# A fused two-layer transformer kernel: the opening reordered (x loaded first, weight pieces later, convolution evictions with channels innermost, one memset moved)

**Profiler page.** The page is one execution under the profiler, slowest core; times in us unless marked ns, Lnnn a source line. Parts: engine busy times, 40 slices in busy tenths (PEclk is TensorE's granted clock), DMA queues, the critical chain, the costliest instruction groups (busy, mean ns, idle before and its releaser), DMA issues.

```text
span 641.7 us, 13476 instructions
## 1 busy us (share of the span) xinstructions
PE 603.3 (94%) x5512; PEld 506.1 (79%) x5512; DVE 381.2 (59%) x672; ACT 341.8 (53%) x860; POOL 208.0 (32%) x218
## 2 busy tenths in 40 slices
PE   4688999999999999999999999999999989899996
PEld 1567888888888888888877878888787868678875
DVE  3589788777876565785765244171424566574543
ACT  2495687767785544553345454454544445456430
POOL 0566343444426503651234040140403233331000
PEclk9588999999999999999999999999999989999989
DMA  8551000000000148355002020111200010200023
GB/s 278 187 229 44 2 2 3 3 2 3 1 2 3 59 131 241 114 180 164 1 2 67 2 98 2 34 56 46 75 25 0 2 34 2 87 12 1 1 67 131
DMA packets 13676, 38.35 MB, mean 60 GB/s; under 512 B 2320, under 2 KB 3856, under 8 KB 13008
## 3 DMA queue, kind: packets, MB, share of 16 engines
q1 hardware_dynamic: 13376, 36.46, 17.8%
q10 hardware_dynamic: 240, 1.05, 0.6%
HBM read 36.39 MB, written 1.11 MB: 58 GB/s over the span
## 4 chain that ended last, share of the span: by engine, by line
PE 76%; DVE 10%; ACT 5%; DMA 3%; issue 2%; SPq 1%; POOL 1%; DVEq 0%; ACTq 0%
PE ps L1471 18%; PE ps L1473 17%; PE ps L1472 17%; PE ps L1589 8%; PE ps L1774 4%; PE ps L1548 2%; DMA xT<-in_x_T 2%; ACT hid L683 2%; PE ps L1762 1%; PE ps L1578 1%; PE ps L1566 1%; PE ps L1500 1%; PE ps L1959 1%; DVE strm_lo L1309 1%; SPq L444 1%
## 5 line engine op out<-in xcount | busy, mean ns | idle before, releaser
L516 POOL TENSOR_TENSOR w_lo<-raw_w,w_hi 128x1024 fp32r<-128x1024 f32 x24 | 58.5, 2457 | 160.7 <-ACT w_hi L652 138.0
L1309 DVE SCALAR_TENSOR_TENSOR strm_lo<-ps,col,strm_hi 128x512 fp32r<-128x512 f32 x32 | 23.9, 751 | 103.1 <-ACT strm_hi L909 102.1
L1471 PE MATMUL ps<-w_hi,act_hi 128*128 128x512 f32 x160 | 66.0, 412 | 5.4 <-DVE act_lo L1061 2.7
L891 ACT ACTIVATE work<-ps,col 128x512 f32<-128x512 f32 x64 | 44.0, 689 | 45.7 <-PE ps L1473 45.6
L1471 PE MATMUL ps<-act_hi,w_hi 128*128 128x512 f32 x160 | 64.3, 402 | 2.0 <-ACT work L891 0.9
L1472 PE MATMUL ps<-w_lo,act_hi 128*128 128x512 f32 x160 | 63.5, 397 | 0.0
L1473 PE MATMUL ps<-w_hi,act_lo 128*128 128x512 f32 x160 | 63.4, 396 | 0.0
L1473 PE MATMUL ps<-act_hi,w_lo 128*128 128x512 f32 x160 | 62.9, 393 | 0.0
L1472 PE MATMUL ps<-act_lo,w_hi 128*128 128x512 f32 x160 | 62.8, 393 | 0.0
L1589 PE MATMUL ps<-raw_w,xT 128*128 128x256 f32 x256 | 61.3, 380 | 0.0
L1589 PEld LDWEIGHTS ps<-raw_w,xT 128*128 128x128 f32 x256 | 46.3, 190 | 5.3
(11 more groups left out here) (197 smaller groups left out, 1447.3 us busy)
## 6 DMA issues: line engine op xcount, KB each, us to landing
raw_w<-in_w_attn SPq DMA_DIRECT2D x20, 512.0 KB, 4.1
raw_s<-in_w_moe SPq DMA_DIRECT2D x11, 384.0 KB, 6.2
work<-comb_dram SPq DMA_DIRECT2D x21, 128.0 KB, 2.9
raw_w<-in_w_qkv SPq DMA_DIRECT2D x4, 512.0 KB, 12.2
raw_w<-in_w_o SPq DMA_DIRECT2D x1, 2048.0 KB, 7.8
work<-comb_dram SPq DMA_DIRECT2D x8, 256.0 KB, 5.7
raw_s<-in_w_ffn SPq DMA_DIRECT2D x8, 256.0 KB, 2.7
bd<-in_w_ada SPq DMA_DIRECT2D x1, 1536.0 KB, 6.4
```

What stands on the lines that cost most here:

```text
L516: G.tensor_tensor(flat(w_lo[:, slot]), raw, flat(f32(w_hi[:, slot])), ALU.subtract).then_inc(s_piece_lo, 1)
L891: A(dst[:, h * BANK:(h + 1) * BANK], src, ACT.Identity, bias=c_(b, 4 * j + h)).then_inc(s_q1_copied, 1)
L1309: V.scalar_tensor_tensor(flat(strm_lo[:, n % SS]), ps[:, 4 + n % 2, :], c_("bv", 4 * UNITS[u][0] + h), flat(f32(strm_hi[:, n % SS])), ALU. ...
L1471: mm(dst, ah, bh, start=start and i == 0, stop=False, **flags)
```

**Old kernel.**

- median of 3 runs: 646.57 us
- profiled execution, its own time: 643.56 us
- its span in the trace: 641.7 us
- mean granted TensorE clock: 0.975
- busy: PE, PEld, DVE, ACT, POOL: 94%, 79%, 59%, 53%, 32%
- chain that ended last, by engine: PE 76%, DVE 10%, ACT 5%, DMA 3%, issue 2%
- first slice of 16 us: PE, DVE, ACT, POOL busy; PE clock; DMA: 0.4, 0.3, 0.2, 0.0; 0.9; 278 GB/s
- third slice (32 to 48 us): PE clock: 0.8

**Reference program.**

```python
x = x + _L0_ffn_ref(_L0_cond_ref(x, cond_2048[:, None, :], L0_cond_b), ...)   # layer 0
x = x + _L1_ffn_ref(_L1_cond_ref(x, cond_2048, ...), ...)                     # layer 1

# _L0_cond_ref: depthwise causal conv1d, then + b
y = conv_general_dilated(x, w, window_strides=(1,), padding=[(K - 1, 0)], feature_group_count=D)
# _L0_ffn_ref
h = rmsnorm(hidden, attn_norm_w)
q = (h @ q_w.T).reshape(B, S, Hq, hd)        # k and v alike, Hq = 16, Hkv = 4, hd = 128
q = apply_rope(rmsnorm(q, q_norm_w).transpose(0, 2, 1, 3), cos, sin)
scores = einsum('bhqd,bhkd->bhqk', q, k) * scale     # causal softmax, times v, times o_w, + hidden
# then: top-2 mixture of 8 experts; layer 1: adaLN attention and MLP, LoRA experts (top 1)
```

**Modification.** All of it lies in the opening, but for the memset. x is loaded first on ScalarE's queue, ahead of the condition windows, and the six weight pieces wait on the sync queue until the windows have landed. ScalarE converts all six pieces before the first convolution eviction (before: three before it, three between the two rounds of evictions). The evictions read and write the same elements, with the channel index innermost in place of the tile index. ScalarE copies the second projection result before it squares the first. The memset of `bd` on GpSimd goes from the middle of tile 0's statistics to the end of the attention stage. TensorE gets 12 and 6 filler transposes around the first `turn_y`, and `turn_y(1)` comes after all five turns of q and k.

```diff
@@ conv_out
-            src = ps[SEQ * q:SEQ * (q + 1), 4:8, :].rearrange("p e (i t b) -> p e i t b", i=SEQ // 2, b=BT)
-            dst = hid[rows].rearrange("p t (e s i c) -> p s c e i t", e=4, s=PAIR, c=2)
-            return dst[:, s, c, :, :, tiles], src[:, :, :, tiles, b]
+            src = ps[SEQ * q:SEQ * (q + 1), 4:8, :].rearrange("p e (i t b) -> p e t i b", i=SEQ // 2, b=BT)
+            dst = hid[rows].rearrange("p t (e s i c) -> p s c e t i", e=4, s=PAIR, c=2)
+            return dst[:, s, c, :, tiles], src[:, :, tiles, :, b]
@@ sync
-            sp.dma_start(xT[:], x_T).then_inc(ld_x, 16)
+            sp.wait_ge(ld_shifts, 16 * (BT + 1))
             for i in range(NPROJ):
@@ gpsimd, in the loop over tiles of stats0
-                if t == 0:
-                    pool.wait_ge(s_ada_mm, 1)
-                    G.memset(bd[:], 0.0).then_inc(s_bd_zero, 1)
@@ gpsimd, ahead of the mixture of experts
             h2_lo(EARLY)
+            pool.wait_ge(s_ada_mm, 1)
+            G.memset(bd[:], 0.0).then_inc(s_bd_zero, 1)
@@ scalar
+            act.dma_start(xT[:], x_T).then_inc(ld_x, 16)
             for g in range(BT - 1):
@@ take_proj
-                A(raw[:, k, :], src, ACT.Copy).then_inc(s_raw_ready, 1)
+                if t >= 1 or k != 1:
+                    A(raw[:, k, :], src, ACT.Copy).then_inc(s_raw_ready, 1)
+                if k == 0 and t == 0:
+                    act.wait_ge(s_proj0, 2)
+                    A(raw[:, 1, :], ps[:, 1, :], ACT.Copy).then_inc(s_raw_ready, 1)
@@ take_qkT
-                    if k == 3 and t + 1 < TILES:
+                    if k == (3 if t >= 1 else 4) and t + 1 < TILES:
                         take_y(t + 1)
@@ scalar, opening
-            for i in range(3):
+            for i in range(NPROJ):
                 piece0_hi(i)
             act.wait_ge(ld_cols, 16)
             act.wait_ge(s_conv_mm, 1)
             take_conv(Y_FIRST)
             take_y(0)
             square_y(0)
-            for i in range(3, NPROJ):
-                piece0_hi(i)
             take_conv(Y_REST)
@@ tensor
+            keep_warm(12, 0)
             turn_y(0)
+            keep_warm(6, 0)
@@
-                        turn_qk(0, range(QK - 1))
+                        turn_qk(0, range(QK))
                         turn_y(1)
-                        turn_qk(0, (QK - 1,))
```

**Forecast.** The opening's chain of waits delays tile 1's projection, after which TensorE runs nearly gapless. Rope 7.4 us earlier plus 1.5 us behind it make 8.9 us less: forecast 638 us, range 634 to 642.5.

**Effect.** Change in run time: -0.94%.

The changed kernel took 639.03 us (median of 9 runs, 633.99 to 641.78), the kernel before 646.57 us (9 runs, 643.39 to 647.81). The ratio is 0.9906, 95% interval 0.9879 to 0.9934, which is 6.1 us less; the two medians as they stand differ by 7.5 us.

The account below looks back on a forecast made before the run.

Parts of the forecast that it names:

- The frame: From tile 1's projection on, TensorE runs nearly gapless; time given back before its start at 57.07 us reaches the end one to one.
- First step: Opening loads: x ahead of the condition windows starts the convolution 3.7 us earlier and the first eviction about 2.8 us earlier.
- Second step: Convolution evictions: channels innermost saves about 0.9 and 2.5 us by round; 2.83 us of conversions between rounds leave ScalarE.
- If the new eviction order were worth nothing, 6 would remain: Opening: without any benefit from the new eviction order, 6 us of the 8.9 us forecast gain would still remain.
- Third step: Between rope and tile 1's projection: `ada` operations drop from 3.37 to about 0.2 us, `turn_y(1)` comes later; 1.5 us less.
- The rival: Opening: held-back pieces land near 27 us, ScalarE evicts 4 us later, projections stay at half clock; 649 us, chance 0.03 slower.

**Why the prediction was right, and where it was not.**

The main cause of the measured 6.1 us is the order of elements in the convolution's evictions: put alone into the kernel before, it gave a ratio of 0.9926 (640.62 us, 4.8 us less), and taken out of the changed kernel, it took the whole gain away (646.46 us, ratio 1.0001). What all the rest adds on top of it, 0.9906 against 0.9926, is not resolved, as the intervals overlap. The prediction, 638 us with a range of 634 to 642.5, held the measured 639.03 us, but its steps were right only in part, and it is luck that a first eviction 3.5 us later than forecast was offset: 2.2 us of it by a shorter way from there to rope, 0.6 by the memset and the turn.

**The frame held.** It said that what the opening gives back ahead of tile 1's projection reaches the end one to one. In the profiles that projection starts at 48.94 us in place of 57.07, 8.1 us earlier, and the spans differ by 8.4 us (633.3 against 641.7). The remainder of the span was 584.6 us before and 584.4 after. In the other profiles it was 581.7 to 587.9 us, by how often the clock fell there, so a single profile shows the one to one only within a few us.

**First step, x loaded first: failed.** It said that x and the condition windows land earlier, the convolution starts 3.7 us earlier and the first eviction 2.8 us earlier. Measured: the convolution started at 15.98 us (15.90 before) and ScalarE's first eviction at 25.05 us (24.34 before), 0.7 us later. Two parts of it were wrong. The windows were to land near 10.5 us, from 2.3 MB at 278 GB/s; the last piece of them landed at 12.2, as before (12.3). From 1.6 to 12.2 us the loads moved 2.39 MB, 226 GB/s in the mean; the 278 GB/s was the mean of the first 16 us, in which the weight pieces had moved at 410 GB/s from 14 us on. And the step left out what waits for which load. x did land early, 5.8 us after its issue and not 10.4. But the constants now took longer than x:
```profile
xT<-in_x_T ACTq DMA_DIRECT2D x1, 1024.0 KB, 5.8
...
cst<-in_consts SPq DMA_DIRECT2D x1, 212.0 KB, 9.9
```
(the changed kernel's loads, us to landing; before, the constants took 5.1 us.) Both VectorE and TensorE wait for the constants ahead of any other load, and the transposes of x began at 12.16 us as before (12.15). With the 212 KB of constants put ahead of x on the same queue, they landed in 3.0 us, the windows at 11.4 us, the convolution started at 12.86 us and VectorE's first eviction came 3.1 us earlier. So 3 us were there to be had in the convolution, and the change did not take them; rope gained 1.9 of them, and what the end gains was not measured (one run, 640.16 us). The page "DMA: Bandwidth & Descriptors" of the Trainium skill, section "Queues, rings and completion order", says that each DMA engine goes round-robin, packet by packet, between the queues that have work for it. By that rule, the trace agrees: from 1.6 to 12.2 us the queue of the constants moved 288 packets, but with only 0.29 MB in them, and the other queue 384 packets with 2.10 MB. Why the constants took 5.1 us beside the windows and 9.9 beside x, no run separates.

**Second step, evictions and conversions: right in mechanism and size.** It said 0.9 us off the first round and 2.5 us off the second, and 2.83 us of conversions gone from between the rounds, after which VectorE leads to rope, as it did. ScalarE's rounds went from 3.32 to 2.39 us and from 6.96 to 4.19, which is 0.9 and 2.8 us; VectorE's second round went from 7.04 to 4.69. For 256 elements more, ScalarE's eviction took 0.45 us more before (0.42 to 0.87) and 0.22 us after (0.30 to 0.52): 1.8 and 0.9 ns an element. The number of elements and the result are the same; the inner step in `hid` is 8 bytes and no longer 1,024, that in PSUM 128 bytes and no longer 16, and the innermost run is 16 elements and no longer 2 or 6. The page "Advanced Engine Details and Errata" of the Trainium skill, section "SBUF Cachelines", says that accesses that stay in a 16-byte line run at full speed and that each access in another line pays. By that rule, the trace agrees, with half the time an element; no run separated the write side from the read side or from the length of the run. Rope started at 35.3 us where the prediction said 34: 6.1 us earlier, not 7.4. The first eviction came 3.5 us later than forecast (25.05 against 21.5), and 2.2 us of that came back, because from there to rope it took 10.3 us where the forecast had 12.5. The savings that it named behind the first eviction add to 6.2 us, from 17.0 before, which leaves 10.8; the sum counted only 4.6 of them.

**"If the new eviction order were worth nothing, 6 would remain": failed, and worst of all.** With the old order in the changed kernel nothing remained. The sum was off by itself, too: 8.9 less 0.9 and 2.5 is 5.5. Up to rope the steps added up: the way there grew by 3.25 us where the two terms have 3.4. What was left out lies behind rope, and it is TensorE's clock. With slow evictions TensorE finished its first four projections and then idled 3.05 us for ScalarE's squares; it went on at 1.2 GHz from 39.8 to 45.6 us, and again from 49.0 to 55.7. Half of each stretch, 2.9 and 3.3 us, is an estimate of what it cost TensorE. From rope to tile 1's projection it was 19.1 us against 13.6, 5.5 us more, on top of the 3.25 us that the evictions themselves cost; the runs lost 6.1 us in all, so these two profiles overstate it. In the changed kernel the same wait was 0.27 us and the clock stayed full. That the clock fell because of the evictions is argued and not shown: in the kernel before, with the same slow evictions, the wait was 2.68 us and the clock stayed full behind it, and stretches like the second came in profiles with a short wait as well.

**Third step, the memset and the turn: right in the trace, not resolved in the time.** It said that two small VectorE operations on `ada`, beside GpSimd's memset of `bd`, fall from 3.37 to 0.2 us and rope's end to tile 1's projection from 4.7 to 3.2 us. Measured in the profiles: 0.42 us, and 2.6 us, so 2.1 us less and not 1.5. With both put back the two operations took 3.37 us again, but the kernel took 641.44 us, ratio 0.9908 (0.9874 to 0.9943) against 0.9906 for the full change. An effect of 2 us on the median is neither shown nor excluded.

**ScalarE's new order**: with the six conversions split again and the old order of copies and squares put back, the ratio was 0.9940 (0.9910 to 0.9969, 642.50 us), about 2 us less gain, by intervals that overlap; in the profile the way from the first eviction to rope was 3.1 us longer. **Loading order, hold-back and fillers together** showed no gain without the rest: 646.23 us, ratio 0.9993 (0.9967 to 1.0019).

**Why the profile shows more than the runs.** The sum on the path was forecast as 8.9 us, the profiles show 8.1, the runs 6.1 by the ratio and 7.5 by the medians. The profiled execution of the changed kernel had a mean granted clock of 0.991 and a span of 633.3 us; over its nine runs the means were 0.986 and 636.7 us, and the four runs at a clock of 0.981 had spans of 638.3 to 639.9 us. Part of the gain hangs on whether the clock holds, and one profile shows one draw of it.

The rival, slower at 649 us because the held-back pieces land near 27 us, did not happen: ScalarE's last conversion started at 23.22 us and it had 0.77 us to spare before the convolution was done.

**What to carry to other kernels.**

For small strided evictions, try the order of the inner loops before moving any work: here it halved the time of each element and added no work. Before moving a load ahead, list what every waiting engine needs first; a 212 KB load that is left on the other queue can hold back everything. And where an engine feeds TensorE in bursts, shortening it may be worth more than its own time, if it also keeps the clock up; here the old eviction order cost 3.25 us of eviction time and the whole gain of 6.1 us, but why the clock fell was not settled.

**What the runs showed of the hardware.**

- **The clock fell without an idle gap as well.** With the memset put back, TensorE had waited only 0.25 us before its fifth projection and was busy from then on, yet it was at half the clock from 43.7 to 50.5 us, in the 48 matmuls of 32 columns (7.29 us against 5.44) and the turns behind them. Of eight profiles, five had such a stretch in or right after those matmuls (the kernel before 49.4 to 52.8 us) and three had none, the changed kernel's among them. A long wait does not decide it either: at the same place, 2.68 us idle in the kernel before were followed by the full clock, and 2.60 us, with ScalarE's old order put back, by half. What decides it stays open. A half-clock stretch of 3.4 us in the full part of the kernel costs about 1.7 us: from tile 1's projection to the end it took 581.7 us in the one profile with no such stretch up to the last few us, and 586.2 to 587.9 in those with three.
- **A pause in the convolution.** TensorE stopped behind the same matmul, the 158th recorded of 256, in all eight profiles, with all its operands ready: for 0.95 us in the kernel before and 0.63 with the new eviction order alone, and for 2.37 to 3.54 us in the six kernels that hold the weight pieces back (3.25 in the changed kernel, 2.37 with the constants first). In the changed kernel the pause lasted from 18.82 to 22.07 us, whereas VectorE had made the last Toeplitz block at 19.16, so nearly all of it was lost to the convolution: a cost of the change that no run tried to take away. The DMA view of those 3.3 us has one packet of the instruction queue among the weight pieces:
```profile
q1 hardware_dynamic: 301, 1.07, 80.3%
q8 instruction: 1, 0.02, 1.7%
```

Read in steps of 0.25 us, TensorE went on 2.35 to 2.61 us after the start of the step with such a packet in every one of the eight profiles, whether it had paused for 0.6 us or for 3.5. That it waited for its next instructions is a guess that no run tried. The page "Runtime: NRT & Kernel Launch" of the Trainium skill, section "Instruction fetch mechanics", says that instructions come in blocks of 16 KiB by the sequencer's own DMA queue and that this is mostly hidden; the packet's size agrees (a microsecond that held nothing else moved 16 GB/s, which is 16 KB), and the pause, if it is that, was not hidden.
- **Two engines on SBUF.** Four small products of VectorE took 0.90 us without GpSimd at work and 3.70 us beside GpSimd's subtraction, and two operations on 64 columns took 0.42 us alone and 3.37 us beside GpSimd's memset of 3.51 us.
